# The last three tiles of adj loaded by halves of their columns, in rows of 2 KB

**Trace summary.** The page is one execution under the profiler, slowest core; times in us unless marked ns, Lnnn a source line. Parts: engine busy times, 40 slices in busy tenths (PEclk is TensorE's granted clock), DMA queues, the critical chain, the costliest instruction groups (busy, mean ns, idle before and its releaser), DMA issues.

```text
span 73.2 us, 1596 instructions; the slowest of 8 cores (72.4 to 73.2 us)
## 1 busy us (share of the span) xinstructions
PE 66.2 (90%) x567; PEld 53.0 (72%) x567; DVE 51.6 (71%) x174; ACT 35.4 (48%) x83; POOL 19.1 (26%) x34
## 2 busy tenths in 40 slices
PE   4999999999999966999999999999999999999500
PEld 3659988987888843884788685667468898899400
DVE  0073069899699992999989975840223998999960
ACT  5264738999593989803567043761430015131110
POOL 5002340053916472707783011600000000000000
PEclk9999999999999999999999999999999999999985
DMA  0795999999999970080030330333000000007422
GB/s 0 202 245 164 314 333 306 313 311 391 344 300 324 325 74 6 9 69 3 0 72 0 72 72 9 72 72 72 0 0 0 0 9 0 0 0 286 141 74 76
DMA packets 7095, 9.27 MB, mean 127 GB/s; under 512 B 4656, under 2 KB 4912, under 8 KB 6960
## 3 DMA queue, kind: packets, MB, share of 16 engines
q1 hardware_dynamic: 6544, 9.05, 43.0%
q10 hardware_dynamic: 544, 0.13, 3.0%
HBM read 7.08 MB, written 1.05 MB: 111 GB/s over the span
## 4 chain that ended last, share of the span: by engine, by line
PE 46%; DMA 26%; DVE 11%; SPq 7%; ACT 4%; issue 2%; DVEq 0%
DMA adj_in<-adjt 18%; DMA x1t<-x_parts 8%; PE uz_ps L386 5%; PE uz_ps L393 5%; PE uz_ps L387 5%; PE agg_ps L332 5%; PE agg_ps L320 4%; PE agg_ps L326 4%; SPq L157 4%; PE agg_ps L355 3%; PE agg_ps L353 3%; PE agg_ps L354 3%; DVE res L780 2%; PE tr_ps L353 2%; PE tr_ps L355 2%; PE tr_ps L354 2%
## 5 line engine op out<-in xcount | busy, mean ns | idle before, releaser
L201 POOL TENSOR_SCALAR adj_h<-adj_in,scale 128x1024 f16<-128x1024 f32 x8 | 9.2, 1150 | 10.0 <-DVE scale L714 10.0
L608 ACT ACTIVATE std<-moments,eps 128x1 f32<-128x1 f32 x16 | 4.7, 291 | 14.2 <-DVE moments L757 14.1
L730 DVE SCALAR_TENSOR_TENSOR adj_l<-adj_in,scale,adj_h 128x1024 f16<-128x1024 f32 x8 | 10.2, 1273 | 0.0
L206 POOL TENSOR_SCALAR x<-pre,less_mean,rstd 128x256 f32<-128x256 f32 x8 | 6.7, 844 | 11.6 <-DVE less_mean L761 9.0
L332 PE MATMUL agg_ps<-y_h,adj_l 128*128 128x257 f16 x56 | 9.0, 273 | 0.0
L565 ACT ACTIVATE adj_l<-adj_in 128x1025 bf16<-128x1025 f32 x8 | 8.4, 1053 | 1.0 <-DMA adj_in<-adjt 0.9
L326 PE MATMUL agg_ps<-y_l,adj_h 128*128 128x256 f16 x56 | 8.8, 272 | 0.0
L320 PE MATMUL agg_ps<-y_h,adj_h 128*128 128x257 f16 x56 | 8.1, 273 | 0.0
L623 ACT ACTIVATE z_h<-uz_ps 128x256 f16<-128x256 f32 x8 | 3.1, 383 | 10.0 <-PE uz_ps L393 9.9
L794 DVE SCALAR_TENSOR_TENSOR z_l<-uz_ps,z_h 128x256 f16<-128x256 f32 x8 | 3.4, 421 | 6.0 <-ACT z_h L623 5.9
L386 PE MATMUL uz_ps<-w_h,x1t 128*128 128x512 f16 x16 | 6.1, 380 | 1.3 <-DMA x1t<-x_parts 1.3
(11 more groups left out here) (128 smaller groups left out, 160.7 us busy)
## 6 DMA issues: line engine op xcount, KB each, us to landing
adj_in<-adjt SPq DMA_DIRECT2D x8, 512.0 KB, 12.5
xt_in<-xt SPq DMA_DIRECT2D x4, 256.0 KB, 5.0
x_in<-x SPq DMA_DIRECT2D x1, 1024.0 KB, 16.1
w_in<-w SPq DMA_DIRECT2D x1, 512.0 KB, 11.4
out<-res SPq DMA_DIRECT2D x1, 512.0 KB, 3.0
k_in<-k SPq DMA_DIRECT2D x1, 256.0 KB, 3.0
out<-res SPq DMA_DIRECT2D x1, 256.0 KB, 3.0
out<-res SPq DMA_DIRECT2D x2, 128.0 KB, 2.0
```

The lines of the kernel that those rows point to most:

```text
L201: nc.gpsimd.tensor_scalar(adj_h[:, i], adj_in[:, i, 0:N], col(scale, i), 1.0, ALU.mult, ALU.mult).then_inc(adjh_ready, 1)
L730: nc.vector.scalar_tensor_tensor(adj_l[:, i, 0:N], adj_in[:, i, 0:N], col(scale, i), adj_h[:, i], ALU.mult, ALU.subtract).then_inc(adjl_re ...
```

**Old kernel.**

| what | before |
|---|---|
| time, median of 3 runs | 74.88 us (74.65 to 76.86) |
| the profiled execution's own time | 75.07 us |
| its span, slowest of 8 cores (core 6) | 73.2 us |
| TensorE matmuls busy | 66.2 us, 90% |
| VectorE / ScalarE / GpSimd busy | 51.6 / 35.4 / 19.1 us |
| granted TensorE clock, mean of the cores | 0.983 to 1.000 |
| HBM read / written by the core | 7.08 / 1.05 MB |

**Task.**

```python
# x: (8, 1024, 256), adj: (8, 1024, 1024), kernel: (256, 256), W: (256, 512)
def layer0(x, a, kernel):
    out = relu((a @ x) @ kernel)
    mask = (sum(x != 0, axis=-1, keepdims=True) > 0)
    return out * mask

def layer1(x, adj, W):
    deg = sum(adj, axis=-1, keepdims=True)
    agg = (adj @ x) / maximum(deg, 1e-6)
    return relu(concatenate([x, agg], axis=2) @ W.T)

x = layernorm(x + layer0(x, adj, kernel))
x = layernorm(x + layer1(x, adj, W))
```

**Change tried.** The loads of adj 5, 6 and 7 are each issued as two DMAs, one for the columns 0 to 511 and one for 512 to 1023. Each partition's row is then 2 KB instead of 4 KB. Both add 16 to the tile's semaphore, and ScalarE waits for 32 on these three tiles. Bytes, order of the tiles and all the computing stay as they were.

```diff
             def load_adj(i):
                 sp.dma_start(adj_in[:, i, 0:N], adjt[i]).then_inc(adj_loaded[i], 16)
 
+            def load_adj_in_halves(i):
+                for half in (slice(0, N // 2), slice(N // 2, N)):
+                    sp.dma_start(adj_in[:, i, half], adjt[i, :, half]).then_inc(adj_loaded[i], 16)
+
...
             sp.dma_start(x_in[:], x).then_inc(x_loaded, 16)
             for i in range(5, T):
-                load_adj(i)
+                load_adj_in_halves(i)
...
             def abs_adj(i):
-                act.wait_ge(adj_loaded[i], 16)
+                act.wait_ge(adj_loaded[i], 32 if i > 4 else 16)
                 act.wait_ge(least_ready, 2)
```

**Effect.** Slower: a run takes 0.85% more time than it did.

The change makes the kernel slower by 0.85%: over 18 executions of each kernel the ratio is 1.0085, with a 95% interval of 1.0049 to 1.0120. In microseconds this is about 74.7 before and 75.3 after, the medians of the 10 and 6 executions that the ratio uses; in most of the others some cores ran at a mean granted clock of 0.83, which happens to both kernels.

The account below looks back on a forecast made before the run. TensorE, 90% busy, was taken to set the end. About -0.6 us by fairness at even odds and +0.5 us by cost summed to -0.1 us, giving 74.8 us, no change beyond 2%, range 73.9 to 75.8 us.

Parts of the forecast that it names:

- the sign of the sum: Whole kernel: -0.6 us by fairness and +0.5 us by cost were summed to -0.1 us, slightly faster.
- by fairness: First transpose behind the last adj loads: 2 KB packets give way more often; up to 1.25 us back, -0.6 at even odds.
- The cost of 0.5 us: Three late adj tiles: 48 packets of 108 ns per engine, 5.2 us, replace 24 of 194 ns, 4.7 us; loads end later.
- Where the change acts: Before the second layer's first projection, TensorE waits 1.25 us for the transpose of tile 0, alongside the last adj loads.
- small rows cost the engines more: Late adj loads on the DMA engines: 2 KB rows cost more than 4 KB rows, ending the loads 0.5 us later.
- the transpose ends after the loads: At 26:27 engines are still 0.87 busy, so the transpose ends after the loads, 0.5 us later in a shared queue.
- TensorE has no other reason to stand still there: Before the second layer's first projection, only the transpose holds TensorE, so up to 1.25 us could come back.
- the wait is tied to the end of the loads: The first transpose lands 5.70 us after issue beside the last adj loads; seven later ones, after the loads, in 2.4 us.
- The issuing of three more loads on SyncE: On SyncE, three further issues delay nobody, since its next work comes at 29.9.
- The rival: Late 2 KB rows at 162 GB/s: three tiles take 9.7 us, not 4.9; kernel about 78 us; slower-by-over-2% chance 0.07.

**Why the prediction was wrong.**

The forecast was 74.8 us and no change, as the sum of -0.6 us for a transpose that gets its turn more often and +0.5 us for dearer small rows. The kernel became 0.85% slower, 0.6 us, clear of noise. The number lay near, but the sign of the sum did not hold.

The step that failed is the gain of 0.6 us "by fairness": it did not come. The cost of 0.5 us came true in size alone, and by luck, because it was put down to the wrong thing.

- Where the change acts was right. TensorE stands still before the first projection of the second layer, and the span of each of 16 profiled cores is the start of that matmul plus 44.8 to 45.1 us. With this matmul moved 1.6 us later in TensorE's order, halved and whole loads took the same (0.9983 and 1.0001 of the kernel before; mean span of a core 72.43 and 72.52 us).
- **The main cause.** Each half load reads 2 KB out of every 4 KB of memory, and with this layout the last packets of the loads, and the first transpose behind them, end later. Six loads of the same size and with the same 2 KB rows, but packed one behind another in memory, had the mean core span of the kernel before, 72.71 us; the change on the same chip had 73.20 us, 0.49 us more, plus or minus 0.20. In one profile of each, the last load packet ended at 27.07 us with the change and at 26.44 with the packed loads, in the mean of the cores. The forecast never priced the layout in memory.
- The step "small rows cost the engines more" priced rows by their length alone. In time, rows of 2 KB cost nothing that showed: with each late tile in one load of two packed blocks, in rows of 2 KB, the mean core had 72.69 us on that chip, 0.02 us less than before, plus or minus 0.21.
- The size of +0.5 us was near the measured +0.5 to +0.6 us, but it stood on a false footing. It came from 108 ns for a 2 KB packet early in the kernel (0.82 of 16 engines for 2 us and 243 packets at 249 GB/s) against 194 ns for 4 KB. Late in the loads, after 20 us, by the packet records of all cores of the first two profiles, a 2 KB packet took 98 ns after the change and a 4 KB one 181 ns before it. For the three tiles that is 4.7 us on an engine against 4.3, not far from the forecast's 5.2 against 4.7. But this sum does not tell the kernels apart: on the chip of the packed loads a 2 KB packet took 99 ns with the change, 93 with six packed loads and 97 with three loads, and only the change was slower. The packet time of all loads on an engine was 23.1 us before and 23.0 us after.
- The gain of 0.6 us "by fairness" is the term that turned the sum. It was half of 1.25 us, the longest wait of the eight cores; their mean was 0.53 us. Before the change, on core 2, packets of the transpose that began at 25.53, 26.04 and 26.24 us all ended at 27.32 us, 0.7 us after the last load packet. On four of the eight cores of that profile the last packet of the transpose ended 0.47 us after the last load packet, on the others 0.5 to 0.8 us after it. This reads as packets held until the slowest engine is through its loads, and then an earlier turn on the other engines brings nothing; the records do not name the engine of a packet, so that reading is not shown. From issue to landing the transpose took 4.9 us in the mean of the cores before and 5.1, 5.6 and 5.3 us in the three profiles of the change, 5.1 with the six packed loads. The packed loads have the small packets too, without the gaps, and gained nothing (0.00 us, plus or minus 0.21); a small gain with an equal cost beside it is not excluded. The forecast said itself that the transpose ends after the loads; from that, its own gain should have been near zero, and the sum about +0.5 us.
- That a transfer has landed only when all of its engines, here 16, are through is what the Trainium skill, "DMA: Bandwidth & Descriptors", says under "Why a DMA increments its semaphore by 16 and not by 1". The trace agrees as far as it goes: on core 2 before, the first projection started at 28.00 us, after the last packet of the transpose at 27.35.
- That TensorE has no other reason to stand still there did not hold in the one order in which it was tried. With the first projection moved back, so that other matmuls came earlier, TensorE waited 0.41 to 0.66 us on each of 16 profiled cores for VectorE to free a bank, and the kernel gained nothing (1.0001).
- That the wait is tied to the end of the loads was right. With 256 KB less to load ahead of the three late tiles the kernel took 0.9940 of the time, and with loads cut by partitions, which ran slower, the transpose took 8.9 us to land on the slowest core and the kernel 1.0689.
- The issuing of three more loads on SyncE delayed nothing, as forecast: six packed loads cost nothing.
- The rival, late 2 KB rows that run at the 162 GB/s of a stretch early in the kernel and a time of 78 us, did not happen; between 24 and 25 us they ran at 328 GB/s.

What stays open is why memory that is read with gaps lets the last packets end later while the bulk runs at the same rate. The runs show the dependence on the layout, not its mechanism. The Trainium skill, "DMA: Bandwidth & Descriptors", section "Latency and other measured facts", tells of copies slowed by a large row pitch in HBM and advises laying tiles out contiguously. The pitches measured there are 512 KiB and more, against 4 KB here, and the cause is marked as an inference; no run here shows that it is the same effect. The advice agrees with the 0.49 us.

**What to carry to other kernels.**

When a load is cut, look at what the pieces leave between them in memory, before the length of the rows and the number of loads: halves from packed blocks cost nothing that showed here (within 0.21 us), and halves that skip every other 2 KB cost 0.5 us in the mean of the cores. A small transfer behind big ones landed here only after the last of their packets, so what shortened its wait was fewer bytes ahead of it (256 KB less gave 0.6%), not smaller pieces. Where the slowest of eight cores is the time, compare the mean over cores and executions before reading the difference of two profiles: here the profiles' slowest spans differed by 0.9 us while their means were equal, and over many executions the mean moved by 0.5 us.

**What the runs showed of the hardware.**

- Loads of 64 partitions were dearer than loads of 128. With the three late tiles cut by partitions, rows still 4 KB, the late 4 KB packets took 264 ns in the mean of the cores instead of 181, and the kernel 6.9% longer (part of it at a lower granted clock, 0.963 to 0.970 on four cores).
- A transpose by DMA that lands in 2.4 us with nothing beside it took 3.3 to 6.4 us behind the loads (5.8 to 8.9 behind those cut by partitions). In the kernel before, its last packet ended 0.47 to 0.8 us after the last load packet on every core.
- Loads that read 2 KB out of every 4 KB of memory ended later than the same loads from packed memory (last packet at 27.07 us against 26.44, in one profile of each) and cost a core 0.49 us, plus or minus 0.20.
- Moving one wait of TensorE away (up to 1.25 us on the slowest core) gained nothing (1.0001), as the next one, 0.41 to 0.66 us for a bank that VectorE had to free, took its place.
